# Opening in four statistics groups, later tiles of batch 1, score banks copied one at a time, and longer warm-up runs on TensorE, in a gated text-attention and FFN block

## The edit

In the opening the last eight tiles are normalised as two groups of four, each with its own chain of 14 operations. ACT copies the third feature part out of PSUM and DVE the fourth; the held pieces 6 to 8 are summed by DVE for all rows, in two halves (`half_sum`), and ACT takes each half in one instruction; the tanh of part 1 comes after the copies of tiles 8 to 11. PE no longer interleaves the third projection with the transpositions of tiles 12 to 15 but does one after the other, with runs of 6, 8, 10 and 12 `keep_warm` products between instead of one run of 24. Pieces 0 to 5 are released to PE one at a time (`early_done`).

In the loop, text columns are projected ahead of pieces 8, 16 and 24 instead of 2, 14 and 26, with the row of constants (`CROW_AT`) at piece 27 instead of 30; the tiles of batch 1 are normalised and transposed eight pieces later; the three score banks are copied at three pieces instead of one, PE waits at the stage's start for one bank at a time, and the transpositions, shifts and sums of the scores move by some pieces. Ahead of the last unit of twelve pieces PE runs 30 `keep_warm` products, and after the last scores 140 instead of 100, then 34 instead of 28.

```diff
         MAX0_AT = {12 + 4 * i: i for i in range(BT)}
-        TEXT_AT = {2 + 12 * (e - 1): e for e in range(1, EC)}
+        TEXT_AT = {8 + 8 * (e - 1): e for e in range(1, EC)}
-        SPREAD_AT, CROW_AT, MASK_AT = 18, 30, 82
+        SPREAD_AT, CROW_AT, MASK_AT = 15, 27, 80
-        NORM_AT = {164 + 6 * i: i for i in range(BT)}
+        NORM_AT = {172 + 6 * i: i for i in range(BT)}
...
-        RHO_AT = {PER_B + 9: 0, LAST + 30: 1}
-        TSCORE_AT = {PER_B + at: (0, c) for c, at in enumerate((3, 6, 34, 40))}
-        TSCORE_AT.update({LAST + at: (1, c) for c, at in enumerate((42, 48, 100, 112))})
-        SHIFT_AT = {PER_B + at: (0, c) for c, at in enumerate((20, 26, 48, 54))}
+        RHO_AT = {PER_B + 9 + 6 * k: (0, k) for k in range(KG)}
+        RHO_AT.update({LAST + 30 + 4 * k: (1, k) for k in range(KG)})
+        TSCORE_AT = {PER_B + at: (0, c) for c, at in enumerate((18, 22, 40, 46))}
+        TSCORE_AT.update({LAST + at: (1, c) for c, at in enumerate((46, 52, 100, 112))})
+        SHIFT_AT = {PER_B + at: (0, c) for c, at in enumerate((32, 37, 54, 60))}
-        SUMS_AT = {PER_B + at: (0, c) for c, at in enumerate((62, 72, 82, 92))}
+        SUMS_AT = {PER_B + at: (0, c) for c, at in enumerate((66, 76, 86, 96))}
...
-            early_tanh(0, 0, 6)
+            early_tanh(0, 0, FIRST)
             copy_feat_first(1)
-            early_tanh(1, 0, 6)
             for i in range(8, 12):
                 copy_first(i)
-            early_tanh(0, 6, EARLY)
-            early_tanh(1, 6, EARLY)
-            early_tanh(2, 0, 6)
-            early_tanh(3, 0, 6)
-            act.wait_ge(late_sums, 3)
-            rest = ring[:, 6 * S:9 * S].rearrange("p (t r) -> p t r", t=3)[:, :, 1024:S]
-            nc.scalar.activation(rest, rest, ACT.Tanh).then_inc(tanh_done, 1)
+            early_tanh(1, 0, FIRST)
+            copy_feat_first(2)
+            early_tanh(2, 0, FIRST)
+            held = ring[:, FIRST * S:EARLY * S].rearrange("p (t r) -> p t r", t=EARLY - FIRST)
+            act.wait_ge(half_sums, EARLY - FIRST)
+            nc.scalar.activation(held[:, :, 0:S // 2], held[:, :, 0:S // 2], ACT.Tanh)
+            early_tanh(Q4 - 1, 0, FIRST)
+            act.wait_ge(half_sums, 2 * (EARLY - FIRST))
+            nc.scalar.activation(held[:, :, S // 2:S], held[:, :, S // 2:S], ACT.Tanh).then_inc(early_done, EARLY - FIRST)
...
-            first_stats(4, BT // 2, 2)
+            first_stats(4, 6, 2)
+            first_stats(6, BT // 2, 3)
...
-            for part in (2, 3):
-                dve.wait_ge(feat_ready, part)
-                dve.wait_ge(projected, part + 1)
-                move(feat[:, 0, part * 512:(part + 1) * 512], bank(FB[part % 2])).then_inc(feat_ready, 1)
-            dve.wait_ge(feat_ready, Q4)
+
+            def half_sum(half):
+                rows = slice(half * S // 2, (half + 1) * S // 2)
+                for t in range(FIRST, EARLY):
+                    v.tensor_scalar(ring[:, t * S:(t + 1) * S][:, rows], feat[:, 0, rows], atxt[:, 0, t:t + 1], None,
+                                    ALU.add).then_inc(half_sums, 1)
+
             dve.wait_ge(atxt_ready, 1)
-            for t in range(6, EARLY):
-                v.tensor_scalar(ring[:, t * S + 1024:(t + 1) * S], feat[:, 0, 1024:S], atxt[:, 0, t:t + 1], None,
-                                ALU.add).then_inc(late_sums, 1)
+            dve.wait_ge(feat_ready, 2)
+            half_sum(0)
+            dve.wait_ge(feat_ready, 3)
+            dve.wait_ge(projected, 4)
+            move(feat[:, 0, 3 * 512:S], bank(FB[1])).then_inc(feat_ready, 1)
+            dve.wait_ge(feat_ready, 4)
+            half_sum(1)
...
-            keep_warm(24)
+            keep_warm(6)
             for i in range(8, 12):
                 transpose_rows(x_first(i), i)
-            for k in range(EC):
-                project(2, (k,))
-                transpose_rows(x_first(12 + k), 12 + k)
+            keep_warm(8)
+            project(2)
+            for i in range(12, BT):
+                transpose_rows(x_first(i), i)
+            keep_warm(10)
             project(3)
+            keep_warm(12)
...
-                if p == PER_B:
-                    pe.wait_ge(rho_copied, KG)
+                if PER_B <= p < PER_B + T and (p - PER_B) % 32 == 0:
+                    pe.wait_ge(rho_copied, (p - PER_B) // 32 + 1)
...
+                if p == UNITS[-3][0]:
+                    keep_warm(30, 0)
                 score(p)
...
-            keep_warm(100)
+            keep_warm(140)
...
-            keep_warm(28)
+            keep_warm(34)
```

More of the change, by code:

```diff
@@ L180, in flamingo_gated_block @@
         alpha_ready = sem("alpha_ready")
-        late_sums = sem("late_sums")
+        half_sums = sem("half_sums")
+        early_done = sem("early_done")
         sgux_ready = sem("sgux_ready")
@@ L490, in early_tanh @@
                     last = nc.scalar.activation(ring[:, t * S + part * 512:t * S + part * 512 + 512], feat[:, 0, cols], ACT.Tanh, bias=atxt[:, 0, t:t + 1])
-                    if part == Q4 - 1 and t % 3 == 2:
-                        last.then_inc(tanh_done, 1)
+                    if part == Q4 - 1:
+                        last.then_inc(early_done, 1)
             for i in range(4):
@@ L745, in copy_feat, with soft_rho @@
                 move(feat[:, home, col:col + 512], bank(FB[n % 2])).then_inc(feat_ready, 1)
-            def soft_rho(bt):
+            def soft_rho(bt, k):
                 dve.wait_ge(scored, PER_B * (bt + 1))
-                for k in range(KG):
-                    v.tensor_scalar(rho_sb[:, k, :], bank(k), negm[:, k, bt:bt + 1], None, ALU.add).then_inc(rho_copied, 1)
+                v.tensor_scalar(rho_sb[:, k, :], bank(k), negm[:, k, bt:bt + 1], None, ALU.add).then_inc(rho_copied, 1)
             def by_tile(t):
@@ L1056, in project_text, with keep_warm @@
                 last.then_inc(txt_projected, 1)
-            def keep_warm(n):
+            def keep_warm(n, to=WB[0]):
                 for _ in range(n):
-                    mm(bank(WB[0])[:, 0:P], identb[:, :], identb[:, :], start=True, stop=True)
+                    mm(bank(to)[:, 0:P], identb[:, :], identb[:, :], start=True, stop=True)
             pe.wait_ge(consts_ready, 1)
```

14 lines of the change are left out of this document (8 added, 6 removed).

## The computation

```python
feat_proj = layernorm(x) @ W                       # 2 x 2048 x 512
txt_proj  = text @ Ws                              # 2 x 77 x 512
h   = tanh(txt_proj[:, None, :, :] + feat_proj[:, :, None, :] + b)   # every row with every text token
rho = h @ w + masked                               # 2 x 2048 x 77
att = softmax(rho, axis=-1)
txt_h = att @ text
x = x + tanh(g_xattn) * (tanh(txt_h @ Wcw + bcw) * layernorm(x) + tanh(txt_h @ Wcb + bcb))
xq = act_fake_quant(layernorm(x))                  # one scale from the largest |value| of the tensor
h  = act_fake_quant(silu(xq @ qw_gate.T) * (xq @ qw_up.T))
x = x + tanh(g_ffn) * (h @ qw_down.T)
```

## Baseline

| | us |
|---|---|
| median of three runs | 1372.93 |
| the profiled execution, its own time | 1375.13 |
| its span in the profile | 1373.2 |
| start of the first tanh unit of the loop (L534) | 55.70 |
| end of the last tanh unit | 1119.4 |
| busy PE / DVE / ACT | 1117.5 / 1166.2 / 1245.0 |

### One profiled run, no edit

One profiled execution on the slowest core, in us unless ns is written; L12 is line 12 of the kernel. 1 busy time (PEld: TensorE's weight loads), 2 busy tenths in 40 slices (PEclk: granted clock), 3 DMA queues, 4 the chain that ended last, 5 costly groups with the idle time before them and its releaser, 6 DMA issues.

```text
span 1373.2 us, 16916 instructions
## 1 busy us (share of the span) xinstructions
PE 1117.5 (81%) x6941; PEld 353.4 (26%) x6963; DVE 1166.2 (85%) x1668; ACT 1245.0 (91%) x456; POOL 14.0 (1%) x32
## 2 busy tenths in 40 slices
PE   6888778788656787679889798787677779999998
PEld 5321112112111121112122122121111135444443
DVE  7688899986999889687999888777899967888776
ACT  4899999999899999999999999999999976555695
POOL 4000000000000000000000000000000000000000
PEclk9999899999899999899999999999998889999999
DMA  6000011100110001000000100000000004733196
GB/s 224 1 16 1 32 47 54 54 16 16 32 45 24 23 16 35 2 1 1 0 22 21 44 1 1 1 0 0 1 1 0 1 1 133 228 81 85 58 354 221
DMA packets 45107, 65.13 MB, mean 47 GB/s; under 512 B 19004, under 2 KB 21068, under 8 KB 45030
## 3 DMA queue, kind: packets, MB, share of 16 engines
q1 hardware_dynamic: 44128, 63.72, 14.6%
q10 hardware_dynamic: 197, 0.32, 0.1%
q0 software_dynamic: 704, 0.01, 0.0%
HBM read 46.20 MB, written 14.16 MB: 44 GB/s over the span
## 4 chain that ended last, share of the span: by engine, by line
ACT 76%; PE 19%; DVE 3%; DMA 1%; issue 1%; SPq 0%; DVEq 0%
ACT big L534 75%; PE ps L1241 10%; PE ps L1258 6%; PE ps L1047 1%; DMA wgu<-in_x_dram 1%; DVE big L733 1%; PE ps L1060 0%; ACT big L490 0%; PE ps L1218 0%; PE ps L1036 0%; PE ps L1104 0%; PE ps L1109 0%; DVE big L991 0%; SPq L336 0%; ACT big L527 0%
## 5 line engine op out<-in xcount | busy, mean ns | idle before, releaser
L534 ACT ACTIVATE big<-big 128x6144 f32<-128x6144 f32 x204 | 1056.7, 5268 | 5.8 <-DVE big L733 5.8
L733 DVE TENSOR_SCALAR big<-big,atxt 128x1536 f32<-128x1536 f32 (+2 forms) x915 | 794.1, 922 | 120.2 <-PE ps L1104 115.8
L1104 PE MATMUL ps<-big,wslide 128*32 128x512 f32 x4312 | 607.6, 621 | 193.8 <-ACT big L534 187.4
L1104 PEld LDWEIGHTS ps<-big,wslide 128*32 128x32 f32 x4312 | 131.5, 112 | 613.0 <-ACT big L534 318.6
L1047 PE MATMUL ps<-big,aux 128*128 128x512 f32 x256 | 144.9, 654 | 2.5 <-ACT big L476 1.6
L1241 PE MATMUL ps<-aux,wgu 128*128 128x512 bf16 x666 | 146.2, 379 | 0.7
L1109 PE MATMUL ps<-big,wslide 128*32 128x512 f32 x616 | 91.6, 710 | 39.3 <-ACT big L534 39.3
L579 ACT ACTIVATE aux<-ps,sgux 128x512 f32<-128x512 f32 x88 | 60.4, 687 | 69.0 <-PE ps L1241 66.3
L1241 PEld LDWEIGHTS ps<-aux,wgu 128*128 128x128 bf16 x680 | 66.4, 98 | 80.2 <-DMA aux<-aux 0.5
L991 DVE SCALAR_TENSOR_TENSOR big<-ps,sgux,aux 128x512 f32<-128x512 f32 x88 | 66.0, 750 | 17.8 <-PE ps L1241 13.4
L1258 PE MATMUL ps<-wd,wgu 128*128 128x512 bf16 x344 | 75.6, 379 | 0.4
(11 more groups left out here) (164 smaller groups left out, 398.9 us busy)
## 6 DMA issues: line engine op xcount, KB each, us to landing
aux<-in_x_dram SPq DMA_DIRECT2D x96, 256.0 KB, 2.8
out_dram<-aux SPq DMA_DIRECT2D x32, 256.0 KB, 3.9
hidden_spill<-big SPq DMA_DIRECT2D x6, 768.0 KB, 4.3
big<-hidden_spill SPq DMA_DIRECT2D x6, 768.0 KB, 7.0
wgu<-in_x_dram SPq DMA_DIRECT2D x11, 256.0 KB, 7.4
aux<-in_L_ffn_w_gate_dram SPq DMA_DIRECT2D x11, 256.0 KB, 2.7
aux<-in_L_ffn_w_up_dram SPq DMA_DIRECT2D x11, 256.0 KB, 3.0
aux<-in_L_ffn_w_down_dram SPq DMA_DIRECT2D x4, 704.0 KB, 4.0
```

Of the source, the lines that this page charges most:

```text
L534: nc.scalar.activation(unit, unit, ACT.Tanh).then_inc(tanh_done, 1)
L733: v.tensor_scalar(ring[:, place(p)], src, atxt[:, e, bt * T + t:bt * T + t + 1], None, ALU.add).then_inc(sums_ready, 1)
L1104: last = mm(bank(k)[32 * part:32 * part + 32, :], wslide[:, e, 31 - g:63 - g], unit[:, part * 512:(part + 1) * 512], start=(e == 0 and g = ...
```

## Expected

ACT bounds the kernel up to 1119.4 us, then PE, with about 11 us of standing ACT to win. 1375.13 - 4.8 - 4.7 + 0.5 - 0.5 = 1365.6, less 2.2: 1363.4; range 1360.5 to 1368.0.

## Measured

Change in run time: -0.98%.

The changed kernel takes 1363.65 us in the median of six runs (1362.78 to 1364.79). The kernel before, on the same chip, took 1375.92 in the median of six (1372.75 to 1381.54). The medians lie 12.3 us apart. The ratio estimated from the runs is 0.9902, with a 95% interval of 0.9884 to 0.9920, which is about 13.5 us (11.0 to 16.0): faster, clear of the noise, by about one per cent. Two things stand beside each other in this: the time came out where the prediction put it, and the gain is larger than the 9.5 us that it summed.

The account below looks back on a forecast made before the run.

Parts of the forecast that it names:

- the 9.5 us that it summed: Whole kernel: 4.8 from the opening, 4.7 from the copy, end +0.5 and -0.5, against the profiled 1375.13.
- 2.2 were taken off: Whole kernel: profiled run lies 2.2 above the median of 1372.93, so 1365.6 became 1363.4.
- the two large terms: Opening, 4.8 us less, and the copy into `xnT` in the loop, 4.7 us less.
- The opening, -4.8: Up to the first loop unit: it starts at 50.9 instead of 55.70, 4.8 us less.
- the bounds of 1.4 and 5.1: Opening: 1.4 left if PE's clock falls again, 3.4 lost; above, 0.3 more than 4.8.
- the predicted 2.0: Opening, ahead of the lower half: ACT waits 2.0 us instead of 4.97.
- the 50 to 52 given as a sign: End of the opening: ACT's first loop unit at 50 to 52 us; later than 53 would be wrong.
- The copy, -4.7: Loop, copy into `xnT`: ACT's waits of 3.09 and 1.64 go with tiles eight pieces later; bounds 1.9 and 4.73.
- The rival that the wait moves to the pile: Loop, pieces 172 to 182: 2.8 us too many on DVE, 1366.2; chance 0.09.
- The switch and the text, nothing: Switch to batch 1 and text columns: ACT ran there without a gap, PE has room; no gain.
- The products at the end, +0.5 and -0.5: End: 30 products cost 0.5 (0 to 1.0); FFN's start gains 0.5 (0 to 1.0).
- The clock in the opening: Opening: PE's clock 1.00 from 30 to 45 us; rival that it falls, up to 3.4 lost, chance 0.21.

Follow-up runs that it names:

- before_b: The kernel before, unchanged, profiled a second time on another chip; 1379.64 us.
- before_c: The kernel before, unchanged, profiled a third time; 1379.63 us.
- e2_tiles: Kernel before with only the tiles of batch 1 eight pieces later; 1368.32 us, ratio 0.9937.
- e1_opening: Changed kernel with batch 1's tiles at old pieces, score banks copied together, no 30 products, 100 and 28 at the end; 1368.76 us, ratio 0.9938.
- e12_text_banks: Changed kernel with text columns, spread, row and mask steps at old pieces and the three score banks copied at once; 1362.91 us, ratio 0.9897.
- e11_warm_end: Kernel before with only the end's products added: 30 ahead of the last unit but two, 140 and 34 for 100 and 28; 1374.78 us, ratio 0.9985.
- e4_nowarm_open: Changed kernel without the opening's four rows of 6, 8, 10 and 12 warm-up products; 1362.88 us, ratio 0.9900.
- e9_tail: Changed kernel with 100 and 28 products ahead of the end instead of 140 and 34; 1363.41 us, ratio 0.9908.

## Afterwards

### Why the prediction was right, and where it was not

**The time, 1363.4 against 1363.65, is right by two misses of the same size, and that is luck.** The terms were summed against the profiled run, 1375.13 - 9.5 = 1365.6, and its like after ran at 1363.46: 2.2 us of gain were missed, half of them by the arrival of x (below). Then 2.2 were taken off because the profiled run lay that far above the median of three. That step was wrong: over the 41 runs of before that stand beside the results here (medians of 1375.92, 1378.24, 1377.26 and 1377.55) the median is 1377.57 (1372.64 to 1381.54), so the profiled run was not a long one but 2.4 shorter than usual. Nor do the changed kernel's runs inherit a shift: they lie within 2.0 us. Three runs that spread over 4.8 us could not carry a correction of 2.2. What is right apart from luck are the two large terms.

**The opening, -4.8: right in kind, too small.** The same interval gave -5.76, outside the bounds of 1.4 and 5.1. The wait ahead of the lower half was 1.44 instead of the predicted 2.0, and the first unit followed the last small tanh with no wait at all, at 48.84 and so ahead of the 50 to 52 given as a sign. Of the 0.96 too little, 0.56 is this wait. Most of the rest is that ScalarE's rows overlap by about 0.1 (the row at 39.65 takes 2.76, to 42.41, and the next starts at 42.32), which adding up durations leaves out; the 0.3 that the upper bound allowed for semaphores was read from no row. A further 1.10 came from an earlier first early tanh, 22.84 instead of 23.94. No part of the change made that: over fourteen profiles that start lies from 22.23 to 23.94, and before_b and before_c have 22.77 and 22.80 with the old code. The prediction had no term for when x arrives, and its profile happened to have the latest arrival.

**The copy, -4.7: right.** ScalarE's two waits of 3.09 and 1.64 are gone, e2_tiles shows the change of eight pieces alone doing it, e1_opening shows them intact without it. The rival that the wait moves to the pile falls with the profiles of e2_tiles and of the changed kernel, where ScalarE waits nowhere near it. The loop gave 5.13, 0.40 more than these waits. About 0.3 of it is lost at the same two stops, beside the idle time. ScalarE in the kernel before:

```profile
321.70 20.96 ACT L534 ACTIVATE big<-big 128x6144 f32<-128x6144 f32 x4
```

From here to the row at 358.02 six units took 36.32, and at the 5.22 a unit of e2_tiles they take 31.3: the stall costs 5.0, not 4.73. The remaining 0.1 is less than the 0.5 by which loops of either kind differ (1058.55 to 1059.02 without the stall, 1063.66 to 1064.16 with it).

**The switch and the text, nothing: right** (e12_text_banks).

**The products at the end, +0.5 and -0.5: the signs right, the sizes off, and the base of it incomplete.** The 30 products cost 0.81 in the profile after, a slow unit ahead of them being the case foreseen, within the bounds. The FFN's start gave 0.26. But the prediction took one execution as the kernel: it held that the FFN's start loses 0.5, 1.0 at most, and before_b and before_c lose 1.9 there (20.6 against 18.7), besides 1.5 at the last scores. For the usual run of before the warm end is worth 2.1 us, not 0 (e11_warm_end). The prediction said itself that the slow part shifts from run to run and drew from it that the unit can't be fixed; it should have drawn that the profile is one draw, and priced the end from both sides for the kernel before too.

**The clock in the opening** stayed whole, as forecast, but the products put there are not needed for it: in the one profile without them (e4_nowarm_open) the order alone keeps it so.

**The gain of the usual run.** Three parts were measured by themselves: about 5 us for the stall (two kernels), 4.7 to 7.7 for the opening (26.0 against 30.7 to 33.7 in the profiles), and about 2 for the warm end, in the kernel before. They do not simply add up to the 13.5. The changed kernel's median lies 5.1 below that of e1_opening, which is the stall alone, and 4.7 below that of e2_tiles, which is the opening of its profile alone (30.67 against 26.00); both have the old end, and in their profiles it is a fast one (2.24 and 18.7). So beside either change the warm end gives nothing that these runs can tell, and this is the likely reason why the two changes alone add up to more than both together. Why the end is slow in two of three profiles of before and fast in those two kernels is not shown. How the spread of 8.8 splits among the places is shown by three profiles of before only, and the late runs of e4_nowarm_open, e9_tail and e2_tiles (1367.95, 1369.69, 1372.49) were not seen in a profile.

### What to carry to other kernels

Sum a change against the profiled run, and do not add the distance to a median of three when these three lie 5 us apart: look first at whether what spreads them is something the change removes. Cut several profiles of one kernel into the same few stretches and subtract; that showed here three places of low clock, of which the first profile had none where it costs much. Take the products out of a stretch once to see whether they or its order keep the clock: in the profile of this opening the order did, at the last unit of this loop the products did. And when two changes alone give more than both together, look for a third place that is faster with either of them.

### What was not expected of the hardware

One and the same opening takes 30.7 to 33.7 us by where TensorE's low clock falls. A row of 28 to 100 small products ahead of the work at the end does not fix the place of the low clock. It fell behind waits of 2.43 to 2.93 us, onto the scores (3.43 instead of 1.92), the last unit (6.20 instead of 4.66) or the FFN's first products (2.74 instead of 1.56). It does not fall behind every such wait: behind the same wait of 2.93 the first scores took 1.92 in one run of before and 3.43 in another, and a unit of the changed kernel behind 2.43 us took 2.78, at the full clock:

```profile
1062.13 2.78 PE L1123 MATMUL ps<-big,wslide 128*32 128x512 f32 x24 [2.43 <-ACT big L537]
```
